# Drives by diagonal matrices of B, C spread through device memory, and all state sums on TensorE

## The diff under test

B is no longer multiplied into `u`: POOL multiplies the identity matrix by the columns of B (128 x 4 blocks of 128, kept in the place of w2), and PE multiplies the transposed `u` by these diagonal matrices. The rows of C go to device memory and come back spread over all partitions (kept in the place of w1). DVE weighs only the first state of each pair, POOL the second (for the last step DVE does both), and PE sums both states in every step. w2 and w1 are loaded once their places are free. Most `keep_busy` matmuls between the steps are gone, and `pack_wo` moves up by one step.

```diff
+        c_flat = nc.dram_tensor("c_flat", (NCH, N * CH), FP32, kind="Internal").ap()
+        c_wide = w1[:, :, :].rearrange("p e f -> p (e f)").rearrange("p (a n t) -> p a n t", a=PAIRS, n=2)
+        diags = w2[:, :, :, :].rearrange("p e f d -> p (e f d)").rearrange("p (a t n e) -> p a t n e", a=PAIRS, t=CT, n=2)
...
+            def widen_c(c, p):
+                sp.dma_start(c_wide[:, p, :, :].rearrange("q n t -> q (n t)"), c_flat[c, 2 * p * CH:2 * (p + 1) * CH].partition_broadcast(P)).then_inc(c_in[p], 16)
...
+            flatten_c(0)
+            for p in range(PAIRS):
+                widen_c(0, p)
             sp.wait_ge(consts.sem, consts.at("pad_row"))
             sp.dma_start(k_stack[PAD_ROW:PAD_ROW + 1, :, 0:CH], pad_row).then_inc(pad_in, 16)
-            sp.dma_start(w1[:, :, :], w1_d).then_inc(ffn_in, 16)
+            sp.dma_start(b2r[:, :], b2_d).then_inc(ffn_in, 16)
+            flatten_c(1)
+            for p in range(PAIRS):
+                sp.wait_ge(weighed.sem, weighed.at((0, p)))
+                sp.wait_ge(pool_weighed.sem, pool_weighed.at((0, p)))
+                widen_c(1, p)
+
+            sp.wait_ge(drive_ps.sem, drive_ps.at(order[-1]))
             sp.dma_start(w2[:, :, :, :], w2_d).then_inc(ffn_in, 16)
-            sp.dma_start(b2r[:, :], b2_d).then_inc(ffn_in, 16)
+            sp.wait_ge(weighed.sem, weighed.at((1, 5)))
+            sp.wait_ge(pool_weighed.sem, pool_weighed.at((1, 5)))
+            sp.dma_start(w1[:, 0:6, :], w1_d[:, 0:6, :]).then_inc(ffn_in, 16)
 
             for j in range(1, PARTS):
                 for of_q in range(PARTS):
                     stack(sp, "k0", j, of_q, k_stack[:, :, 0:CH])
             for of_q in range(PARTS):
                 stack(sp, "k2", 0, of_q, k2_stack[:, :, 0:SK])
+            sp.wait_ge(weighed.sem, weighed.at("last"))
+            sp.wait_ge(pool_weighed.sem, pool_weighed.at(order[-2]))
+            sp.dma_start(w1[:, 6:E, :], w1_d[:, 6:E, :]).then_inc(ffn_in, 16)
...
+            def make_diags(c, p):
                 pool.wait_ge(xp_sb.sem, xp_sb.at((c, "b1")))
-                pool.wait_ge(ut_sb[c].sem, ut_sb[c].at("ut"))
                 if c:
-                    pool.wait_ge(weighed.sem, weighed.at((0, p)))
-                    pool.wait_ge(carry.sem, carry.at(p))
...
+                    pool.wait_ge(drive_ps.sem, drive_ps.at((0, p)))
+                diag_sb.by(pool.tensor_tensor(diags[:, p, :, :, :].rearrange("p t n e -> p (t n) e"), ident[:, :].unsqueeze(1).to_broadcast([P, 2 * CT, P]),
+                                              bt[:, c, p, :, :].rearrange("p t n -> p (t n)").unsqueeze(2).to_broadcast([P, 2 * CT, P]), ALU.mult), (c, p))
+
+            def weigh_second(c, p):
+                k = order.index((c, p))
+                pool.wait_ge(c_in[p], 16 * (c + 1))
+                pool.wait_ge(scanned.sem, scanned.at((c, p)))
+                if back(c, p, W_RING):
+                    pool.wait_ge(pe_summed.sem, pe_summed.at(back(c, p, W_RING)))
+                pool_weighed.by(pool.tensor_tensor(wy[:, k % W_RING, :, 1, :], hs[:, p, :, 1, :],
+                                                   c_wide[:, p, 1, :].unsqueeze(1).to_broadcast([P, DT, CH]), ALU.mult), (c, p))
...
             def weigh(c, p):
                 k = order.index((c, p))
-                dve.wait_ge(c_ps.sem, c_ps.at((c, p)))
+                dve.wait_ge(c_in[p], 16 * (c + 1))
                 dve.wait_ge(scanned.sem, scanned.at((c, p)))
...
-                weighed.by(nc.vector.tensor_tensor(wy[:, k % W_RING, :, :, :].rearrange("p d n t -> p d (n t)"),
-                                                   hs[:, p, :, :, :].rearrange("p d n t -> p d (n t)"),
-                                                   ps[:, c_bank(c, p), :].unsqueeze(1).to_broadcast([P, DT, 2 * CH]), ALU.mult), (c, p))
+                for n in range(2 if (c, p) == order[-1] else 1):
+                    weighed.by(nc.vector.tensor_tensor(wy[:, k % W_RING, :, n, :], hs[:, p, :, n, :],
+                                                       c_wide[:, p, n, :].unsqueeze(1).to_broadcast([P, DT, CH]), ALU.mult), "last" if n else (c, p))
...
             def drive(c, p):
...
-                for t in (1, 0):
-                    pe.wait_ge(scaled_sb[t].sem, scaled_sb[t].at((c, p)))
-                    for d in range(DT):
-                        for n in range(2):
-                            at = n * CH + t * P
-                            last = mm(ps[:, drive_bank(p) + d, at:at + P], scaled(p)[:, t, n, tile(d)], ident[:, :],
-                                      start=(t == 1 and n == 0), stop=(t == 0 or c == 0), is_transpose=True, skip_group_check=True)
+                pe.wait_ge(ut_sb[c].sem, ut_sb[c].at("ut"))
+                pe.wait_ge(diag_sb.sem, diag_sb.at((c, p)))
+                for d in range(DT):
+                    to = ps[:, drive_bank(p) + d, :].rearrange("p (n t) -> p n t", n=2)
+                    for t in range(CT):
+                        last = mm(to[:, :, tile(t)], uT[:, c, t, tile(d)], diags[:, p, t, :, :], start=True, stop=True)
                 drive_ps.by(last, (c, p))
...
             def sum_states(c, p):
...
-                for n in PE_SUMS[c, p]:
-                    if (c, p) == order[-1]:
-                        pe.wait_ge(weighed.sem, weighed.at("added"))
+                for n in range(2):
+                    if n == 0:
+                        pe.wait_ge(weighed.sem, weighed.at((c, p)))
+                    elif (c, p) == order[-1]:
+                        pe.wait_ge(weighed.sem, weighed.at("last"))
                     else:
-                        pe.wait_ge(weighed.sem, weighed.at((c, p)))
+                        pe.wait_ge(pool_weighed.sem, pool_weighed.at((c, p)))
                     last = mm(two(ps[:, 5, :]), ident[:, :], wy[:, order.index((c, p)) % W_RING, :, n, :], start=(p == 0 and n == 0),
...
             project_dt(0)
             project_b(0)
             project_x(1)
-            keep_busy(3, 0)
             turn_u(0)
+            keep_busy(3, 4)
+            drive(*order[0])
             project_dt(1)
-            keep_busy(7, 4)
-            drive(*order[0])
-            spread_c(*order[0])
             project_b(1)
             drive(*order[1])
             keep_busy(4, 7)
             drive(*order[2])
-            keep_busy(6, 7)
             for s in order:
-                if nxt(*s, 2):
-                    spread_c(*nxt(*s))
...
                 if s == (1, 0):
-                    keep_busy(10, 7)
+                    pack_wo()
                     continue
```

More of the change, by code:

```diff
@@ L45 @@
 ONES = struct.unpack("<f", bytes([0x80, 0x3F, 0x80, 0x3F]))[0]
-DRIVE_RING, DA_RING, W_RING = 2, 3, 3
-SCALE_AHEAD = 4
+DRIVE_RING, DA_RING, W_RING = 2, 3, 4
+DIAGS_AHEAD = 4
 PT_RING = 2 * GH
@@ L113, in decoder_kernel @@
         w_xp = sb("w_xp", [P, DT, RANK + 2 * N])
-        w_bc = sb("w_bc", [P, DT, PARTS * 2 * N])
         w_dt = sb("w_dt", [RANK, DI])
@@ L154, in decoder_kernel @@
         bt = sb("bt", [P, NCH, PAIRS, CT, 2])
-        bcs = sb("bcs", [PARTS * 2 * N, NCH, CH], BF16)
-        bcr = sb("bcr", [PARTS * 2 * N, CH])
-        bcm = sb("bcm", [PARTS * 2 * N, CH], BF16)
+        c_rows = sb("c_rows", [N, NCH, CH])
         spa = sb("spa", [P, DT, CH])
@@ L290, in decoder_kernel @@
         back = lambda c, p, k=1: order[order.index((c, p)) - k] if order.index((c, p)) >= k else None
-        PE_SUMS = {(c, p): (0,) if p < 5 or (c, p) == order[-1] else (0, 1) for c, p in order}
-        POOL_SUMS = {s: tuple(n for n in (1, 0) if n not in PE_SUMS[s] and s != order[-1]) for s in order}
         BY_DVE = {("k1", 0, 0), ("q2", 0, 1), ("q2", 1, 1)}
@@ L300, in decoder_kernel @@
         chunks = range(NCH)
-        consts = sig("consts", ["ident0", "ident", "select0"] + [f"select{j + 1}" for j in range(PARTS)] +
-                     ["mask0", "mask1", "masks", "maskk", "prefer", "sum0", "sum", "down0", "down",
+        consts = sig("consts", ["ident0", "ident", "mask0", "mask1", "masks", "maskk", "prefer", "sum0", "sum", "down0", "down",
                       "k2", "k2_ones", "ctx4", "k", "v1", "v1_one", "v2a", "v2b", "v2a_one"] + [f"v2b_one{c}" for c in range(GH)] +
@@ L320, in decoder_kernel @@
         silu = sig("silu", [("x", 0, 0), ("x", 0, 1), "z", ("x", 1, 0), ("x", 1, 1)])
-        xp_ps = sig("xp_ps", [(0, "dt"), (0, "bc"), (0, "b"), (1, "dt"), (1, "bc"), (1, "b")])
+        xp_ps = sig("xp_ps", [(0, "dt"), (0, "c"), (0, "b"), (1, "dt"), (1, "c"), (1, "b")])
         xp_sb = sig("xp_sb", [(c, "dt") for c in chunks] + [(c, s) for c in chunks for s in ("b0", "b1")])
-        bc_split = sig("bc_split", [(0, s) for s in ("p0", "rest", "p1", "mid", "p2")] + [(1, "p0"), (1, "rest")])
-        bc1_split = sig("bc1_split", ["p1", "mid", "p2"])
+        c_rows_sb = sig("c_rows_sb", chunks)
+        c_out = once("c_out")
+        c_in = [once(f"c_in{p}") for p in range(PAIRS)]
         dt_ps = sig("dt_ps", chunks)
```

(116 more changed lines are left out.)

30 lines of the change are left out of this document (5 added, 25 removed).

## What the kernel has to compute

```python
dt = jax.nn.softplus(jnp.einsum('blr,rd->bld', dt, W_dt) + b_dt)
A = -jnp.exp(A_log)

def step(h, inp):
    dt_t, B_t, C_t, x_t = inp
    dA = jnp.exp(dt_t[..., None] * A)
    dBx = dt_t[..., None] * B_t[:, None, :] * x_t[..., None]
    h = dA * h + dBx
    y_t = jnp.sum(h * C_t[:, None, :], axis=-1)
    return (h, y_t)
...
y = ys.transpose(1, 0, 2) + xc * Dp
y = y * _silu(z)
```

## The kernel as it stood

| | |
|---|---|
| median of 3 runs | 184.75 us (184.56 to 185.02) |
| profiled execution, time / span of slowest core | 184.84 us / 183.0 us |
| busy over the span: PE / DVE / ACT / POOL | 165.1 / 131.8 / 109.9 / 59.3 us |
| scans on DVE (L1123) | 16 of 2277 ns |
| weighing on DVE (L1143) | 16 of 1206 ns |
| scaling by B on POOL (L602), 128x512 | 16 of 1039 ns |
| adding states on POOL (L627), 128x512 | 1.27 us each |
| first matmul on the key stack (L1791) | starts at 96.49 us |

### One profiled run, no edit

The page is one execution under the profiler, slowest core; times in us unless marked ns, Lnnn a source line. Parts: engine busy times, 40 slices in busy tenths (PEclk is TensorE's granted clock), DMA queues, the critical chain, the costliest instruction groups (busy, mean ns, idle before and its releaser), DMA issues.

```text
span 183.0 us, 4344 instructions; the slowest of 8 cores (182.2 to 183.0 us)
## 1 busy us (share of the span) xinstructions
PE 165.1 (90%) x1623; PEld 118.1 (65%) x1623; DVE 131.8 (72%) x277; ACT 109.9 (60%) x264; POOL 59.3 (32%) x110
## 2 busy tenths in 40 slices
PE   7898998679799898699999889999899999999994
PEld 2445575437346485454577458688586988979894
DVE  3796649999999979994458894698216981566462
ACT  3569699999987518020277758495865556325320
POOL 6596092999556475704058000000000000000000
PEclk9999699999999999999999999999999999999999
DMA  3770899200000000002621100000000000000000
GB/s 78 132 261 2 220 294 319 96 0 0 0 4 0 0 0 0 0 18 48 55 34 25 26 19 4 1 4 5 3 4 4 0 3 4 4 2 16 0 4 14
DMA packets 5402, 7.77 MB, mean 42 GB/s; under 512 B 2443, under 2 KB 4997, under 8 KB 4997
## 3 DMA queue, kind: packets, MB, share of 16 engines
q1 hardware_dynamic: 4973, 7.30, 15.6%
q10 hardware_dynamic: 408, 0.20, 0.6%
HBM read 6.36 MB, written 0.13 MB: 35 GB/s over the span
## 4 chain that ended last, share of the span: by engine, by line
PE 53%; DVE 9%; issue 7%; ACT 6%; POOL 1%; DVEq 0%; POOLq 0%; ACTq 0%
PE ps L1894 8%; PE ps L1909 8%; PE ps L1615 5%; PE ps L1815 4%; DVE wy L1143 3%; PE ps L1791 3%; PE ps L1804 3%; DVE hs L1123 2%; ACT hs L928 2%; PE ps L1582 2%; PE ps L1841 2%; PE ps L1779 1%; ACT k_stack L903 1%; PE ps L1853 1%; PE ps L1634 1%
## 5 line engine op out<-in xcount | busy, mean ns | idle before, releaser
L1123 DVE TENSOR_TENSOR_SCAN hs<-dA,ps 128x1024 f32<-128x1024 f32 x16 | 36.4, 2277 | 2.9 <-PE ps L1582 2.9
L800 ACT ACTIVATE dA<-dts,a_neg 128x255 f32<-128x255 f32 x64 | 27.2, 501 | 3.9 <-DVE hs L1123 3.4
L1492 PE MATMUL ps<-busy 128*128 128x512 bf16 x72 | 20.6, 411 | 1.2 <-DVE dA L1070 1.2
L1615 PE MATMUL ps<-wy,ident 128*128 128x512 f32 x42 | 20.2, 593 | 0.0
L1241 DVE TENSOR_REDUCE nm<-ps 128x1 f32<-128x384 f32 (+1 forms) x32 | 17.9, 615 | 2.7 <-PE ps L1792 2.7
L1143 DVE TENSOR_TENSOR wy<-hs,ps 128x1024 f32<-128x1024 f32 x16 | 19.2, 1206 | 0.0
L602 POOL TENSOR_TENSOR hs<-uT,bt 128x512 f32<-128x512 f32 x16 | 16.4, 1039 | 6.0 <-DVE uT L1209 5.4
L928 ACT ACTIVATE hs<-ps 128x768 f32<-128x768 f32 (+1 forms) x16 | 14.2, 916 | 5.8 <-PE ps L1807 5.8
L1582 PE MATMUL ps<-ident,hs 128*128 128x128 f32 x128 | 16.9, 273 | 0.4 <-POOL hs L602 0.4
L1909 PE MATMUL ps<-w,wy 128*128 128x128 f32 x128 | 16.0, 278 | 0.0
L1894 PE MATMUL ps<-late,w 128*128 128x128 f32 x128 | 15.5, 278 | 0.2 <-ACT late L956 0.2
(11 more groups left out here) (274 smaller groups left out, 338.8 us busy)
## 6 DMA issues: line engine op xcount, KB each, us to landing
w<-in_w SPq DMA_DIRECT2D x2, 2048.0 KB
mats<-in_mats SPq DMA_DIRECT2D x1, 1028.0 KB, 8.4
k_stack<-parts_k SPq DMA_DIRECT2D x6, 64.0 KB
k_stack<-parts_k SPq DMA_DIRECT2D x9, 38.5 KB
x_tok<-in_x SPq DMA_DIRECT2D x2, 128.0 KB, 2.6
w_in<-in_w_in SPq DMA_DIRECT2D x2, 128.0 KB, 3.3
rows<-in_rows SPq DMA_DIRECT2D x1, 196.0 KB, 8.3
k_stack<-parts_k ACTq DMA_DIRECT2D x3, 64.0 KB
```

The costliest lines, as they stand in the source:

```text
L800: last = nc.scalar.activation(dA[:, order.index((c, p)) % DA_RING, d, n, 1:CH], dts[:, c, d, 1:CH], ACT.Exp, scale=a_neg[:, d, 2 * p + n:2 ...
L1123: scanned.by(nc.vector.tensor_tensor_scan(states, dA[:, k % DA_RING, :, :, :].rearrange("p d n t -> p (d n t)"), driven, 0.0, ALU.mult, AL ...
L1492: mm(ps[:, bank, :], busy[:, 0:P], busy[:, :], start=True, stop=True)
L1615: last = mm(two(ps[:, 5, :]), ident[:, :], wy[:, order.index((c, p)) % W_RING, :, n, :], start=(p == 0 and n == 0), stop=(p == PAIRS - 1 a ...
```

## Timing with the edit

The edit cost 4.5% of the run time.

The changed kernel takes 193.47 us (median of 4 runs, 191.94 to 194.21) against 184.88 us for the kernel before (4 runs, 184.56 to 185.33): a ratio of 1.045, 95% interval 1.038 to 1.052. It is 8.6 us slower.

The account below looks back on a forecast made before the run. PE was to bound the scan steps at 3.44 us, the earlier start leaving the stage's end level at 85.3 us; with 0 to 3 us of key-stack stall and some PE gaps, it predicted 186.0 us, range 183.6 to 189.2.

Parts of the forecast that it names:

- 3.44 us a step: Scan steps: PE's need per step, four drive matmuls 1.72 us plus two sums 1.72, making PE the bound at the old pace.
- the first scan starts about 1.8 us earlier, near 23.8 us: Start of the scan stage: no scaling after the transpose of u, so first drive and scan come about 1.8 us earlier.
- an end of the stage at 85.3 us: Gating of the second chunk: PE from 29.5 us, 13 drives (22.4), 16 sums (27.5), 5.9 us between; level with before.
- the new drive in its loop (1.72 us): Steady scan loop: a drive's eight transposes, 0.87 us, become four matmuls of 256 columns, 1.72 us on PE.
- 0 to 3 us of stall: Behind the scan steps: key-stack transfers queue behind 3.5 MB of w2 and w1 until about 90 us; needed by 96.5.
- not at 77: SP's queue: w2 and most of w1, 3.5 MB, enter at about 77 us and hold it until about 90 us.
- DVE's gain is not collected: Scan steps: halved weighing, about 0.65 us, cuts DVE's step from 3.3 to 3.5 to about 2.95 us, without gain.
- the spread rows of C came in time: Scan stage: the rows of C, spread over the partitions, should be there in time; no size given.
- POOL had slack: Scan steps: POOL pays one scaling-sized and one adding-sized operation, about 2.3 us a step, and keeps slack.

## Afterwards

### Why the prediction was partly right and its size wrong

**The main cause: the drives by diagonal matrices make TensorE the bound of the scan steps.** The prediction said so, with 3.44 us a step, and the trace has 3.44 us from drive to drive with no idle time. A drive that was eight transposes of 0.87 us in all became four float32 matmuls of 256 columns, 1.73 us; with two 512-column sums that is more than DVE needs. With only the drives undone the kernel took 184.33 us instead of 193.47 and the scans followed every 2.8 to 3.0 us; with the diagonal drives kept but one 0.86 us sum a step left out it took 185.73. PE's load in the steps decides, in whichever matmul it lies. The weights that are loaded late are the second cause: with them left out the kernel took 190.15 us. With the old drives and w2 loaded early it took 182.93 us, less than the 184.88 before the change, so the rest of the change is a gain.

**The step that failed first: "the first scan starts about 1.8 us earlier, near 23.8 us", and with it an end of the stage at 85.3 us, level with before.** The first scan started at 25.0 to 26.5 us (before at 24.8 to 25.6), and the stage ended at 87.8 to 89.3. The copy of the transposed u and the first drive, before and after the change on the slowest core, and the first drive after the change on core 4:

```profile
22.05 0.69 DVE L1209 COPY uT<-ps 128x512 f32<-128x512 f32 x1 [0.73 <-PE ps L1487]
24.45 1.04 PE L1582 MATMUL ps<-ident,hs 128*128 128x128 f32 x8
...
22.00 0.69 DVE L1174 COPY uT<-ps 128x512 f32<-128x512 f32 x1 [0.75 <-PE ps L1450]
22.79 3.55 PE L1545 MATMUL ps<-w,uT 128*128 128x256 f32 x8 [0.18 <-issue]
...
23.15 1.97 PE L1545 MATMUL ps<-w,uT 128*128 128x256 f32 x8 [0.18 <-issue]
```

The scaling between copy and drive did go away, but three things ate the gain:

- The first drive's own price was left out. Before the change the copy ends at 22.05 + 0.69 = 22.74 us, and a scan at 23.8 leaves 1.1 us for the drive. That is the old one (1.04 us); the new one took 1.97 us where the granted clock was 1.00. These 0.93 us are lost even at the full clock. The prediction priced the new drive in its loop (1.72 us), but not here.
- On the slowest core the first drive took 3.55 us, another 1.58, with a granted clock of 0.66 from 22 to 27 us. Seven dummy matmuls ahead of it were gone, and PE had stood idle for 2.10 us just before the transposes of u. Core 4 had the same 2.10 us and kept a clock of 1.00, so the idle time alone does not decide.
- POOL now makes diagonals while DVE makes u, and DVE's operation took 1.41 us instead of 0.75. On core 4 the copy of the transposed u came 0.60 us later than before (22.36 us against 21.76); on the slowest core it came no later, but no earlier either.

With nine dummy matmuls put into the gap and the diagonals held back until u was made, u took 0.75 us again, the first drive 1.97 us on all cores, and no core's first scan started later than 25.1 us. The first item stays even then: 23.8 us was out of reach.

The rest of the stage was forecast too short as well, by less. From the first scan to the gating it took 62.9 us on every core, against 59.8 before and 61.5 in the prediction (85.3 - 23.8). Of these 1.4 us 0.5 lie ahead of the fourth drive (6.2 us from the first scan against 5.7) and 0.9 behind it (56.7 us against 55.8); no run splits them further. So the stage ended 2.8 us behind the forecast on core 4 (1.4 by the start and 1.4 by the rest) and 4.0 on the slowest core (2.6 and 1.4).

The Trainium skill, SBUF — State Buffer, section "Who interferes with whom", says that a DVE instruction with two SBUF inputs contends with a GpSimd instruction that reads SBUF. The trace agrees: the operation for u has two such inputs and took 1.41 or 0.75 us depending on whether POOL was reading, and DVE's half weighing, which also has two, took between 0.66 and 1.79 us.

**The second step that was too small: "0 to 3 us of stall" for the key stack behind the late weights.** The mechanism was right. The slowest core waited 3.58 us, and the wait had a second price that the prediction had not counted: the clock granted after it was 0.57 for 4 us, another 1.7 us. The other cores waited 0 to 2.6 us, and the metric is the slowest of eight. The weights entered the queue at 80.9 and 82.1 us there and not at 77, but the key stack was needed later too. With the late weights left out the kernel took 190.15 us. With the key stack issued first its wait vanished on all cores, but the small transfers of the score maxima then took 4.5 to 5.5 us behind the weights on seven of eight cores (2.7 us from issue to use before the change), and the kernel took 195.42: the cost is having 4 MB to load at that time, not one order of the queue.

The Trainium skill, DMA: Bandwidth & Descriptors, section "Queues, rings and completion order", says that on each DMA engine the descriptors of a queue are consumed in ring order. Both runs agree: whichever small transfer stood behind the weights came late.

**Right:** PE becomes the bound of the steps, and DVE's gain is not collected; the spread rows of C came in time (no wait for them shows among the waits of DVE or PE); POOL had slack (PE's weight loads waited for it once in the stage, 0.2 us). **In sum:** the range of 183.6 to 189.2 us missed 193.47. The stage that I had ending level with before ended 2.6 to 4.7 us later, core against core, and a wait that was priced at up to 3 us cost 5 on the slowest core. With PE as the bound a late start goes straight through to the end: the 62.9 us from first scan to gating were the same on all eight cores, whether the first scan started at 24.95 or at 26.45 us. And with eight cores the largest delay counts.

One number stays open. With the late weights left out the time lay 3.3 us above the slowest core's span, where it was 1.5 to 2.2 us in the profiled runs of the other kernels discussed here. The spans therefore say 5.1 us for the late weights and the times 3.3, and no run tells why.

### What to carry to other kernels

Before work is moved off the busiest engine, add up a step on the engine that receives it. Here a step of DVE would have gone from 3.3 to about 2.9 us (with the old drives put back it did), and PE's went to 3.44. Price the new operation everywhere it stands, in the start ahead of the loop too: there the doubled drive cost 0.93 us that the forecast had booked as gain. Turning transposes into float32 products of the same number of columns doubled their time (0.87 to 1.73 us). Borrowing the place of a weight for scratch moves its load to a later time; look for every small, urgent transfer there, because here moving one of them ahead only handed the wait to the next, and add what the clock takes after PE has waited (1.7 us here).

### What the hardware showed that I had not expected

- DVE and POOL hold each other up: DVE's 0.75 us for u became 1.41, its 0.66 us half weighing up to 1.79, POOL's 1.27 us weighing up to 1.72. In the steady loop of the changed kernel PE shows no wait for it but 0.2 us of its weight loads; at the start PE's transposes waited for u, which took 0.66 us longer.
- The same program showed the lower clock in the first drive on some cores and not on others: 1.97 us on core 4, 2.54 on core 2, 3.55 on core 3, in one execution. With the old drives in the changed kernel, five of eight cores had a granted clock of 0.61 from 22 to 35 us while core 5 had 1.00. What decides between them no run here shows.
- A drive of eight transposes, 1024 columns in all, took 0.87 us, and 1024 columns of float32 matmul 1.73 us: a factor of 2.
